# A one-core AdaLN block kernel: setup order, increments, bf16 splits and the instruction order of four engines

## The diff under test

- Setup: three small loads (`cT`, `w_mod`, `a_log`) go first under a semaphore of their own; only 4 of the 16 batches of `x` are loaded in setup. The other 12, the late weights and the stores to `sorted_x` are issued in the pipeline's block. The modulation is computed ahead of the tap weights. The block that raised every counter by 2 on SyncE is gone: 11 counters are raised, on TensorE, in the setup block.
- The rms scale stays in PSUM (`qb`) and is read from there; the bf16 splits of B, C and of the maxima read PSUM and write bf16 directly (one VectorE operation fewer for B and C).
- The lists of ScalarE, VectorE and TensorE have another order; VectorE waits for the score products before it writes the third part of the queries and keys.

The diff, cut to the setup and to an excerpt of each list:

```diff
...
         CONSTS = 5
         s_load = ctx.enter_context(nc.semaphore("s_load"))
+        s_first = ctx.enter_context(nc.semaphore("s_first"))
...
-        loads = [(x_all[:], io["x"].rearrange("b d t -> d b t")), (w_inT[:], io["w_inT"]), (w_conv[:], io["w_conv"]),
+        first_loads = [(cT[:], io["cT"]), (w_mod, io["w_mod"]), (a_log[:], io["a_log"])]
+        loads = [(w_conv[:], io["w_conv"]), (w_inT[:], io["w_inT"]), (x_all[:, 0:FIRST], io["x"][0:FIRST].rearrange("b d t -> d b t")),
...
-                 (gate_w[:], io["gate_w"]), (gate_b[:], io["gate_b"]), (cT[:], io["cT"]),
-                 (w_mod, io["w_mod"])]
+                 (gate_w[:], io["gate_w"]), (gate_b[:], io["gate_b"])]
...
-        late_loads = [(w1[:], io["w1"].rearrange("e d h -> d e h")), (w2[:], io["w2"].rearrange("e (c p) d -> p e c d", p=P))]
+        late_loads = [(x_all[:, FIRST:], io["x"][FIRST:].rearrange("b d t -> d b t")), (w1[:], io["w1"].rearrange("e d h -> d e h")), (w2[:], io["w2"].rearrange("e (c p) d -> p e c d", p=P))]
...
+        for name in ("e_turned", "e_xt", "e_up", "e_gelu", "e_down", "e_y",
+                     "f_turned", "f_gate", "f_out"):
+            event(name)
+            raised[name] = 2
+        raised["tokc"] = raised["fin"] = 2
...
+        def start_counts(eng):
+
+            for name, value in raised.items():
+                eng.sem_inc(S[name], value)
+
         with nc.Block() as block:
             @block.sync
             def _(sp):
+                for tile, src in first_loads:
+                    sp.dma_start(tile, src).then_inc(s_first, 16)
                 for tile, src in loads:
                     sp.dma_start(tile, src).then_inc(s_load, 16)
-                sp.wait_ge(s_const, 1)
-                for tile, src in head_loads:
-                    sp.dma_start(tile, src).then_inc(s_late, 16)
-                for tile, src in late_loads:
...
-                rows = sorted_x.rearrange("(p r) w -> p r w", p=P)
-                for k in range(0, PER_P, BLOCK):
-                    sp.dma_start(rows[:, k:k + BLOCK, 0:D], zeros).then_inc(s_late, 16)
-                sp.dma_start(rows[:, :, D:W], unused[:].bitcast(fp32)).then_inc(s_late, 16)
                 sp.wait_ge(s_load, 16 * len(loads))
...
-                act.wait_ge(s_load, 16 * len(loads))
+                act.wait_ge(s_first, 16 * len(first_loads))
...
-                dve.wait_ge(s_load, 16 * len(loads))
+                dve.wait_ge(s_first, 16 * len(first_loads))
                 link(nc.vector.tensor_scalar(c_tmp[:, 0], cT[:], LEAST, None, ALU.max))
                 nc.vector.memset(h1[:, 0:TAPS - 1], 0.0)
-                dve.wait_ge(s_const, CONSTS)
-                for j in range(NH):
-                    for tap in range(TAPS):
-                        last = nc.vector.tensor_scalar(H[0][:, j * TAPS + tap, 0:P], ident[:], w_conv[:, j, tap:tap + 1], None, ALU.mult)
-                last.then_inc(s_diag, 1)
...
-                dve.wait_ge(s_tap, 1)
+                dve.wait_ge(s_load, 16 * len(loads))
+                dve.wait_ge(s_const, CONSTS)
                 for j in range(NH):
-                    nc.vector.scalar_tensor_tensor(w_tap[:, j], ring[j][:].rearrange("p (a c) -> p a c", c=P), float(D),
-                                                   w_inT[:, j * P:(j + 1) * P].rearrange("p (a c) -> p a c", a=1).to_broadcast([P, TAPS, P]),
-                                                   ALU.mult, ALU.mult)
+                    for tap in range(TAPS):
+                        last = nc.vector.tensor_scalar(H[0][:, j * TAPS + tap, 0:P], ident[:], w_conv[:, j, tap:tap + 1], None, ALU.mult)
+                last.then_inc(s_diag, 1)
...
+                dve.wait_ge(s_tap, 1)
+                for j in range(NH):
+                    nc.vector.scalar_tensor_tensor(w_tap[:, j], ring[j][:].rearrange("p (a c) -> p a c", c=P), float(D),
+                                                   w_inT[:, j * P:(j + 1) * P].rearrange("p (a c) -> p a c", a=1).to_broadcast([P, TAPS, P]),
...
-                pe.wait_ge(s_diag, 1)
-                for j in range(NH):
-                    last = nc.tensor.matmul(ring[j][:], mean_d[:], H[0][:, j * TAPS:(j + 1) * TAPS, 0:P], start=True, stop=True)
-                last.then_inc(s_tap, 1)
+                start_counts(pe)
                 pe.wait_ge(s_mod, 2)
                 for m in range(6):
                     last = nc.tensor.matmul(wb[:, m * B:(m + 1) * B], w_mod[:, m], c_tmp[:, 0],
                                             start=True, stop=True)
                 last.then_inc(s_setup, 1)
-
...
+                pe.wait_ge(s_diag, 1)
+                for j in range(NH):
+                    last = nc.tensor.matmul(ring[j][:], mean_d[:], H[0][:, j * TAPS:(j + 1) * TAPS, 0:P], start=True, stop=True)
+                last.then_inc(s_tap, 1)
...
             def count(name, k=1):
-                return times(eng, turn, per[name]) + (shift * per[name] + k + 2)
+                return times(eng, turn, per[name]) + (shift * per[name] + k + raised.get(name, 0))
...
             @block.sync
             def _(sp):
-                start_counts(sp)
-
-        with nc.Block() as block:
-            @block.sync
-            def _(sp):
+                sp.wait_ge(s_const, 1)
+                for tile, src in head_loads:
+                    sp.dma_start(tile, src).then_inc(s_late, 16)
+                for tile, src in late_loads:
+                    sp.dma_start(tile, src).then_inc(s_late, 16)
+
+                rows = sorted_x.rearrange("(p r) w -> p r w", p=P)
+                for k in range(0, PER_P, BLOCK):
+                    sp.dma_start(rows[:, k:k + BLOCK, 0:D], zeros).then_inc(s_late, 16)
+                sp.dma_start(rows[:, :, D:W], unused[:].bitcast(fp32)).then_inc(s_late, 16)
+
                 def turn(k, d, p, prep, scan, query, maxi, weigh):
                     at_q, at_m = counts(sp, k, d - 1), counts(sp, k, d - 2)
...
+                        inverse_root(then, "ln1", prs[:])
                     if weigh:
                         weights(0, 1)
-                    if prep:
-                        log_variance(then, "ln1", pb[:, T:2 * T], eps_ln[:], prs[:])
                     if query:
                         square(at_q, "rms", y_s[:], qsq[:])
-                    if prep:
-                        inverse_root(then, "ln1", prs[:])
+                    if weigh:
+                        weights(1, 2)
                     if scan:
                         keep_c(0, 0)
-                    if weigh:
-                        weights(1, 2)
-                    if query:
-                        log_variance(at_q, "rms", qb[:, T:2 * T], eps_rms[:], qrs[:])
-                        inverse_root(at_q, "rms", qrs[:])
+                    if query:
+                        log_variance(at_q, "rms", qb[:, T:2 * T], eps_rms[:], qb[:, T:2 * T])
+                        inverse_root(at_q, "rms", qb[:, T:2 * T])
                     if weigh:
                         weights(2, 3)
                     if scan:
                         keep_c(0, 1)
+                        decay(0, 0)
                     if prep:
                         act.wait_ge(S["xz_x"], then("xz_x"))
...
@@ -896,16 +897,18 @@
                         ts(h1[:, TAPS - 1:], pcen[:], mod_p[:, 1:2], mod_p[:, 0:1], ALU.mult, ALU.add).then_inc(S["h1"], 1)
                     if scan:
                         scan_states(0)
-                    if query:
-                        nc.vector.tensor_copy(mod_q[:], column(mods, 2, 3, k, d - 1)).then_inc(S["mod2"], 1)
+                    if maxi:
+                        maxima(0, 1)
+                    if query:
                         dve.wait_ge(S["rms_rs"], at_q("rms_rs"))
                         for j in range(NH):
-                            last = stt(y_s[:, j], y_s[:, j], rms_w[:, j:j + 1], qrs[:], ALU.mult, ALU.mult)
+                            last = stt(y_s[:, j], y_s[:, j], rms_w[:, j:j + 1], qb[:, T:2 * T], ALU.mult, ALU.mult)
                         last.then_inc(S["yout"], 1)
+                    if scan:
+                        inputs(1, 0)
                     if maxi:
                         maxima(1, 2)
                     if scan:
-                        inputs(1, 0)
                         inputs(1, 1)
                     if maxi:
                         maxima(2, 3)
@@ -921,49 +924,56 @@
...
                         dve.wait_ge(S["dbl"], then("dbl"))
                         nc.vector.tensor_copy(to[:], pb[0:96, 0:T]).then_inc(S["bc_hi"], 1)
-                        dve.wait_ge(S["bc_hi"], then("bc_hi"))
-                        tt(bc_v[0:64], pb[0:64, 0:T], to[0:64], ALU.subtract).then_inc(S["bc_read"], 1)
-                    if maxi:
-                        maxima(9, 10)
+                    if scan:
+                        inputs(3, 0)
+                    if maxi:
+                        maxima(8, 9)
                     if query:
```

(198 more changed lines are left out.)

138 lines of the change are left out of this document (43 added, 95 removed).

## The program it belongs to

```
mod = silu(c) @ wmod                     # six vectors of 128 per batch: sa, ca, ga, sb, cb, gb
h = layernorm(x) * (1 + ca) + sa
x = x + ga * mamba(h)                    # conv of 4 taps, scan over 256 steps with 16 states x 256 channels,
                                         # gating by silu(z), rms norm, output projection
h = layernorm(x) * (1 + cb) + sb
h = h + attention(layernorm(h))          # 16 heads of width 8, softmax over 256 keys
x = x + gb * (h + moe(layernorm(h)))     # argmax over 8 experts, MLP 128 -> 512 -> 128 with gelu
```

## Where the time went without the edit

| what | value |
| --- | --- |
| time, median of 3 runs | 1398.2 us (1397.66 to 1402.95) |
| time of the profiled execution | 1400.76 us |
| its span | 1399.0 us |
| TensorE matmul busy | 1072.4 us (77%) |
| VectorE busy | 994.0 us (71%) |
| ScalarE busy | 808.1 us (58%) |
| GpSimd busy | 497.7 us (36%) |
| mean granted TensorE clock | 0.82 |

### One profiled run, no edit

How to read it: one execution, slowest core, us unless ns; L and a number is a source line. 1 busy time by engine, 2 the same in 40 slices (tenths; PEclk the granted TensorE clock), 3 DMA queues, 4 the chain that set the end, 5 groups by cost and what they waited for, 6 DMA issues and landing times. The chain is left out here.

```text
span 1399.0 us, 17384 instructions
## 1 busy us (share of the span) xinstructions
PE 1072.4 (77%) x5052; PEld 554.7 (40%) x5053; DVE 994.0 (71%) x1373; ACT 808.1 (58%) x1527; POOL 497.7 (36%) x300
## 2 busy tenths in 40 slices
PE   1037667798988988898989897898887775754993
PEld 0024334344443434444444444343443332313991
DVE  2029889798989888898989898988888734303332
ACT  0045565676867777777777686767775442231440
POOL 2015474352434343343435343434333301601550
PEclk8558889698999889898989899989997855555995
DMA  9930000101000000001010100000000101101224
GB/s 254 112 1 1 0 23 1 23 1 24 4 21 10 14 18 5 23 1 23 0 23 0 23 4 19 9 14 18 5 23 1 24 0 33 45 1 28 67 60 126
DMA packets 71269, 37.86 MB, mean 27 GB/s; under 512 B 18098, under 2 KB 67778, under 8 KB 71234
## 3 DMA queue, kind: packets, MB, share of 16 engines
q1 hardware_dynamic: 68930, 32.69, 12.5%
q0 software_dynamic: 2304, 4.76, 1.0%
HBM read 12.27 MB, written 12.17 MB: 17 GB/s over the span
## 5 line engine op out<-in xcount | busy, mean ns | idle before, releaser
L586 POOL TENSOR_TENSOR H<-H,c_s 128x1024 f32<-128x1024 f32 x128 | 316.8, 2491 | 400.6 <-DVE H L858 400.6
L1064 PE MATMUL bank<-H,ident 128*128 128x512 f32 x512 | 286.4, 694 | 12.7 <-POOL H L586 12.7
L858 DVE TENSOR_TENSOR_SCAN H<-dA,H 128x2048 f32<-128x2048 f32 x64 | 283.7, 4433 | 0.2
L655 ACT ACTIVATE dA<-dt_s,zero,a_neg 128x255 f32<-128x255 f32 x512 | 260.2, 588 | 11.8 <-DVE dt_s L987 11.2
L644 ACT ACTIVATE PT<-bank,zero 128x512 f32<-128x512 f32 x256 | 174.9, 683 | 124.4 <-PE bank L1096 122.5
L870 DVE TENSOR_REDUCE mx<-bank 128x2 f32<-128x512 f32 x256 | 175.0, 684 | 74.3 <-PE bank L1083 71.0
L851 DVE TENSOR_TENSOR H<-u_s,bank 128x512 f32<-128x512 f32 x256 | 160.9, 678 | 12.0 <-PE bank L1064 7.8
L1096 PE MATMUL bank<-stack 51*128 51x256 bf16 x512 | 111.3, 302 | 57.4 <-ACT PT L644 45.5
L1064 PEld LDWEIGHTS bank<-H,ident 128*128 128x128 f32 x512 | 107.0, 224 | 121.7 <-issue 101.1
L1083 PE MATMUL bank<-stack 48*128 48x256 bf16 x512 | 109.0, 297 | 36.2 <-DVE mx L870 35.9
L1049 PE MATMUL bank<-bc,pick 96*128 96x256 bf16 x512 | 101.5, 288 | 31.2 <-DVE H L851 24.7
(11 more groups left out here) (223 smaller groups left out, 1500.9 us busy)
## 6 DMA issues: line engine op xcount, KB each, us to landing
stack<-qk_p SPq DMA_DIRECT2D x384, 32.0 KB
sorted_x<-xf_all SPq DMA_DIRECT2D x10, 512.0 KB
x_all<-in_x SPq DMA_DIRECT2D x1, 2048.0 KB
w<-in_w SPq DMA_DIRECT2D x1, 2048.0 KB
out<-y_s SPq DMA_DIRECT2D x16, 128.0 KB, 1.7
stack<-mx_p SPq DMA_DIRECT2D x96, 4.0 KB
dA<-sorted_x SPq DMA_DIRECT2D x20, 65.0 KB
H<-sorted_x SPq DMA_DIRECT2D x20, 65.0 KB, 1.9
```

The lines of the kernel that those rows point to most:

```text
L586: tt(h, h, c.to_broadcast([P, NH, 2, T]), ALU.mult).then_inc(S["hc"], 1)
L655: last = nc.scalar.activation(dA[g % 2][:, j * U + n, 1:T], dt_u[:, j, 1:T], ACT.Exp, bias=zero[:], scale=a_neg[:, j, unit * U + n:unit * ...
L858: nc.vector.tensor_tensor_scan(flat, dA[g % 2][:].rearrange("p z t -> p (z t)"), flat, 0.0, ALU.mult, ALU.add).then_inc(S["scan"], 1)
L1064: last = mm(yb[:], ident[:], Hv[g % 2][:, :, n], start=g == 0 and n == 0, stop=g == NU - 1 and n == U - 1)
```

## Forecast, written ahead of the run

The prediction took setup to be bound by SyncE's issuing of stores and increments, and full turns by neither TensorE nor VectorE alone but also by in-order waits. It summed 1398 - 43 - 10 = 1345 us, range 1314 to 1366.

## Timing with the edit

The edit saved 6.0% of the run time.

The kernel after takes 1314.8 us (median of 4 executions, 1309.6 to 1320.9), the one before 1399.4 us: a ratio of 0.940 with a 95% interval of 0.936 to 0.944, or 84.6 us less. The profiled execution took 1316.3 us, with a span of 1314.5 us.

What follows compares the result with a forecast made beforehand.

Steps and rivals of the forecast that it cites:

- the first term: Setup: stores and counter increments leave the path, so the pipeline starts when VectorE is done; 41 to 44 us less, 43 summed.
- The second term: Full turns: one VectorE operation fewer per turn and all lists rearranged; about 9 us in 13 turns, 10 in the sum.
- three times 9: Full turns: the uncertainty put on the saving of about 9 us in 13 turns.
- the 22 to 25 us forecast: Setup: when the pipeline starts after the change, where its first matmul started at 66.11 us before.
- I take 0.7 us of 63.3 per turn, about 9 us in 13 turns: Full turns: the saving taken for one removed VectorE operation and rearranged lists, whose new order could not be followed exactly.
- neither engine sets the pace alone: Full turns: TensorE and VectorE are busy about 56 us of 63.3; the remainder is waits of lists in order.
- The forecast's turn of 63.3 us: Full turns before the change: 760 us / 12, by the 12 waits of one kind in the stretch.
- about 56 for both engines: Full turns: busy us of a 63.3 us turn, from TensorE's 761.83 and VectorE's 778.05 of 880 us.

## Afterwards

### Why the prediction was right, and where its sum was off

The forecast was 1345 us, 1314 to 1366, as 43 us from setup and 10 us from the turns. Measured were 1314.8 us: 84.6 us less, half of it from setup and half from the turns and the end. The direction and the first term were right, by the mechanism that was forecast. The second term was too small by a factor of four, 41 us where 10 were forecast and even three times 9 were allowed for; that the time still lies in the range, 0.8 us above its lower end, is luck.

- **Main cause, first half: setup no longer waits for the issuing of stores.** Before, the first matmul of the pipeline stood until 66.11 us, although VectorE had finished setup at 25.2 us, because SyncE was issuing stores and raising counters inside blocks that all engines had to leave. After, it starts at 22.75 us, within the 22 to 25 us forecast. With this part alone the kernel took 1354.7 us and the one before 1397.5 us: 42.8 us, with nothing given back that shows by the stores that now run beside the first turns.
- **Main cause, second half: VectorE loses 3.0 us a turn, and the new order turns that into time.** The step that was off was "I take 0.7 us of 63.3 per turn, about 9 us in 13 turns": measured were 2.7 us a turn. It counted one removed operation and read nothing into where the rms scale lies. The two products with it took 1523 ns each with both tensors in SBUF and take 472 ns with the scale in PSUM, 2.1 us of a turn; the row of the same shape that reads PSUM, at 476 ns, stood in the trace before. The long ones coincide with GpSimd's products, which wait for the same scan: with the scale back in SBUF in the kernel after, the median product took 2304 ns and the time was 1388.6 us, 73.7 us more (per turn 3.9 us from the pair, and 2.0 us from another VectorE operation, `pm` from `pz`, that then also began beside a GpSimd product and took 2630 and not 664 ns); with the pair moved right behind the scan, so that the first product began ahead of GpSimd's, the median was 481 ns and the time 1363.3 us. The Trainium skill states this in "SBUF — State Buffer", section "SBUF: two separate sides": a port pair of SBUF is an exclusive lock between a GpSimd operation that reads SBUF and a VectorE operation with two SBUF inputs; the one that starts first has it for its whole length, and "the other fully blocks". The traces agree: the longest VectorE product of the kernel before, 2575 ns, is about as long as one GpSimd product (2357 ns in the median), and the product that began ahead of GpSimd's stayed short.
- **Neither half of that gives the whole alone.** With the scale in PSUM alone in the old order, the kernel gained 12.3 us in the median, not the 30 that 2.1 us a turn suggested: in the traced execution VectorE's work fell by 1.7 us a turn, but the turn stayed at 64.84 us against 64.76. Four of its ten executions did gain 21 to 26 us; no trace shows why. Scale and splits in the old order were worth 18.0 us; the order on top of them was worth 21.9 us, give or take about 2 us, since the kernel after was timed in another group of runs. With the scale in SBUF the new order is worse than the old: 1388.6 us, with the new splits, against 1354.7 us for the old order with the same setup and the old splits. In the kernel after, with the scale back in SBUF, and with the pair then moved, the turn was VectorE's busy time plus 7.7 to 8.3 us; in the traces of the old order that remainder grew from 7.4 us before to 9.2 and 9.7 us when VectorE's work shrank. So the forecast's reading that neither engine sets the pace alone fits the old order; that the order itself changes this is not shown, since the remainder also goes with the granted clock: 8.0 to 8.1 us in the old order's two turns at a mean clock of 0.92, and 10 us in the kernel after in its two turns at 0.84.
- **A size read wrongly.** The forecast's turn of 63.3 us came from 12 waits in a stretch of 760 us, a stretch that cuts turns at both ends. Between two starts of the same operation, ten turns apart, a turn took 64.8 us. Two slips are small: TensorE's share of a turn of 63.3 us is 54.8 us, where the forecast has about 56 for both engines, and the 9 us of its working are 10 in its sum.
- **What the order does for its 21.9 us is not settled.** Against the kernel with the same setup, scale and splits in the old order, ScalarE's waits for the tap products (4.1 us a turn in the old order) and for a centred result (3.5 us) nearly vanish, while new ones for VectorE's scan and `dt` come up (2.7 us); and TensorE's mean clock is higher: 0.92 over ten turns, against 0.87 in six of ten turns of the old order. At like clock the turns differ little: at 0.92 they took 62.3 and 62.5 us in the old order and 61.8 and 61.9 us in the new. In these traces most of the difference goes with the clock, but whether the clock is its cause or follows from the waits is not shown. One test was made: with small matmuls in TensorE's idle times, the granted clock rose to between 0.89 and 0.95, and the old-order kernel took 1349.8 us, not 1336.7; but the added matmuls are work too.

### What to carry to other kernels

When one operation takes three times as long as another of the same shape, ask what runs beside it before asking which engine is the bottleneck; putting one of two SBUF operands in PSUM brought these from 1523 to 472 ns. The same operand place was worth 12 us in one order and 74 us in another, so operand places and order are tried together; and an operation that is held up can push others into the same collision, so look at every long operation of the new trace and not only at the one that was edited. And work that only needs to be issued does not belong in a block that all engines must leave: here that was 43 us.

### What the runs showed of the hardware that was not expected

The same program's turns differ by the granted TensorE clock. Two turns of the kernel after that run one after the other, in the windows view:

```profile
723.89:785.81 61.92, 56.29 (x271) 27.87 (x270) 54.43 (x74) 47.40 (x91) 24.61 (x12) 0.92 0.06 13
785.81:850.42 64.61, 59.99 (x270) 29.66 (x270) 54.65 (x74) 47.70 (x91) 24.61 (x12) 0.84 0.06 13
```

The instructions are the same, TensorE's busy time is 3.7 us longer at a mean clock of 0.84, and the turn is 2.7 us longer. In steps of 3 us the clock late in the first of these turns is at half of full speed from about 772 to 778 us, and in the second from about 826 to 843 us. It fell behind different points of the same work; the step at which the second turn falls, first in the turn where it holds:

```profile
762.89:765.89 3.00, 2.62 (x25) 1.65 (x26) 3.00 (x4) 1.56 (x3) 0.00 (x0) 1.00 0.06 13
...
824.81:827.81 3.00, 2.62 (x23) 1.52 (x23) 3.00 (x4) 1.55 (x3) 0.00 (x0) 0.76 0.06 13
```

TensorE was busy for 2.62 of the 3 us in both. What decides is not shown.

Less work on another engine went with a lower clock: with the scale in PSUM alone in the old order, every one of the ten turns ran at 0.87, where the kernel before had 0.91 in the mean over its ten, and TensorE's busy time rose from 57.2 to about 58.9 us a turn. That is one trace of each, so that the shorter work lowers the clock is not shown.
